# First edge layer of a four-layer graph network: its first gathers, equality matrices and boundary sums placed into the node pass's last steps

**Profile.** One profiled execution on the slowest core, in us unless ns is written; L12 is line 12 of the kernel. 1 busy time (PEld: TensorE's weight loads), 2 busy tenths in 40 slices (PEclk: granted clock), 3 DMA queues, 4 the chain that ended last, 5 costly groups with the idle time before them and its releaser, 6 DMA issues.

```text
span 3023.8 us, 29980 instructions
## 1 busy us (share of the span) xinstructions
PE 2344.2 (78%) x9660; PEld 1235.1 (41%) x9660; DVE 1855.1 (61%) x3783; ACT 1323.0 (44%) x1975; POOL 1130.3 (37%) x829
## 2 busy tenths in 40 slices
PE   5779999999999645999426666745999889568877
PEld 2345555555555422545212111213444654245455
DVE  3378898898989862243674343463555647827754
ACT  2798888888885430121042222310211113256544
POOL 1363636455465806330244655632111020043322
PEclk8899999999999777999757888877999789679989
DMA  7214333433333216432554555572111021132211
GB/s 205 84 60 123 95 108 96 121 96 107 111 106 95 61 34 175 120 85 85 168 171 132 142 143 158 154 198 82 41 41 41 28 54 28 54 101 64 71 49 52
DMA packets 212760, 297.93 MB, mean 99 GB/s; under 512 B 98580, under 2 KB 98950, under 8 KB 211257
## 3 DMA queue, kind: packets, MB, share of 16 engines
q1 hardware_dynamic: 107696, 213.63, 23.6%
q0 software_dynamic: 104960, 82.99, 11.0%
HBM read 171.39 MB, written 160.48 MB: 110 GB/s over the span
## 4 chain that ended last, share of the span: by engine, by line
PE 40%; DVE 23%; issue 11%; ACT 11%; POOL 6%; DMA 6%; SPq 2%; DVEq 0%; POOLq 0%; ACTq 0%
PE bank L1793 9%; PE bank L849 5%; POOL arena L1428 4%; ACT RD L416 3%; PE bank L2339 3%; DVE st L527 3%; PE bank L829 2%; PE bank L291 2%; POOL arena L941 2%; DMA arena<-y_table,ids 2%; DVE lst L887 2%; PE bank L292 2%; PE bank L2222 2%; ACT arena L469 2%; PE bank L284 1%
## 5 line engine op out<-in xcount | busy, mean ns | idle before, releaser
L941 POOL DMA_INDIRECT arena<-x_table,idd x120 | 151.5, 1263 | 696.5 <-DVE arena L2006 165.0
L284 PE MATMUL bank<-arena 128*125 128x512 f32 x640 | 288.0, 604 | 41.3 <-DMA arena<-x_cols 23.9
L1793 PE MATMUL bank<-arena 128*125 128x512 f32 x640 | 294.5, 617 | 0.7 <-ACT arena L857 0.7
L1428 POOL DMA_INDIRECT arena<-y_table,ids x180 | 229.1, 1273 | 157.9 <-DMA y_table<-arena 105.8
L857 ACT ACTIVATE arena<-bank 128x500 f32<-128x500 f32 (+1 forms) x210 | 115.0, 588 | 382.4 <-PE bank L829 243.9
L300 PE MATMUL bank<-arena 128*125 128x512 f32 x640 | 280.1, 595 | 1.6 <-ACT arena L393 1.6
L1477 PE MATMUL bank<-arena 125*125 125x512 f32 x360 | 203.4, 698 | 99.9 <-DMA arena<-y_table,ids 95.8
L661 POOL TENSOR_TENSOR arena<-arena,rowv 125x512 f32<-125x512 f32 x80 | 106.8, 1369 | 463.0 <-PE bank L292 167.1
L1637 DVE SCALAR_TENSOR_TENSOR arena<-arena,v,bank 125x512 f32<-125x512 f32 x180 | 134.5, 747 | 201.6 <-PE bank L1477 193.0
L1529 ACT ACTIVATE bank<-arena 125x512 f32<-125x512 f32 x180 | 107.9, 601 | 277.2 <-DVE arena L1637 272.2
L849 PE MATMUL bank<-arena 128*125 128x512 f32 x480 | 210.9, 598 | 6.8 <-DVE arena L1347 6.8
(11 more groups left out here) (392 smaller groups left out, 4813.5 us busy)
## 6 DMA issues: line engine op xcount, KB each, us to landing
y_table<-arena SPq DMA_DIRECT2D x36, 896.0 KB
p_table<-arena SPq DMA_DIRECT2D x25, 896.0 KB
z_table<-arena SPq DMA_DIRECT2D x25, 896.0 KB
x_table<-arena SPq DMA_DIRECT2D x25, 896.0 KB
arena<-x_cols SPq DMA_DIRECT2D x20, 1000.0 KB, 6.2
arena<-x SPq DMA_DIRECT2D x20, 896.0 KB
out<-arena SPq DMA_DIRECT2D x20, 896.0 KB
x_by_src<-arena SPq DMA_DIRECT2D x5, 896.0 KB
```

Source lines behind the costliest of these rows:

```text
L284: i = nc.tensor.matmul(b[0:P, :], xT[:, k, j * P:(j + 1) * P], W1r[:, k, :], start=k == 0, stop=k == KC - 1)
L941: nc.gpsimd.indirect_dma_start(out=dst, out_offset=None, in_=table, in_offset=bass.IndirectOffsetOnAxis(ap=idx, axis=0), bounds_check=limi ...
L1428: nc.gpsimd.indirect_dma_start(out=V1[0:P, t, :], out_offset=None, in_=Yd[i % 2], in_offset=bass.IndirectOffsetOnAxis(ap=ids[:, 2, t:t + 1 ...
L1793: i = nc.tensor.matmul(b[0:P, :], fT[:, k, j * P:(j + 1) * P], W[:, k, :], start=k == 0, stop=k == KC - 1)
```

**Old kernel.**

| What | us |
|---|---|
| Median of three runs | 3021.21 (3017.95 to 3030.62) |
| The profiled execution, its own time | 3025.61 |
| Its span in the trace | 3023.8 |
| PE busy | 2344.2 (78%) |
| DVE busy | 1855.1 (61%) |
| ACT busy | 1323.0 (44%) |
| POOL busy | 1130.3 (37%) |

**Reference program.**

```
def sage_conv(x, edge_index, W_l, b_l, W_r):
    src, dst = (edge_index[0], edge_index[1])
    msgs = x[src]
    agg = jax.ops.segment_sum(msgs, dst, num_segments=x.shape[0])
    cnt = jax.ops.segment_sum(jnp.ones((msgs.shape[0],), x.dtype), dst, num_segments=x.shape[0])
    agg = agg / jnp.maximum(cnt, 1.0)[:, None]
    return agg @ W_l.T + b_l + x @ W_r.T
h = jax.nn.relu(sage_conv(x, edge_index, W1_l, b1, W1_r))
return sage_conv(h, edge_index, W2_l, b2, W2_r)
...
x = _layernorm(x + _L0_gnn_ref(x, edge_index, ...), axis=-1)
x = _layernorm(x + _L1_gnn_ref(x, ..., edge_weight, src, dst, 10), axis=-1)
x = _layernorm(x + _L2_gnn_ref(x, src, dst, ...), axis=-1)
x = _layernorm(x + _L3_gnn_ref(x, edge_attr_4, edge_attr_32, edge_index, ...), axis=-1)
```

**Modification.** The end of the first phase (the barrier `end_phase` after the node pass) is taken out on all engines. Parts of the first edge layer move into the last steps:

- POOL starts the 20 x gathers when the tables of the node pass are stored and the records are there. Its first p group waits for `C["xg"]`, the next two for `C["o"]`, and the target rows for `C["out"]`, each of the last group.
- Step 21 (`BUILD0`): ACT makes the diagonal keys, tile by tile, into five pieces (`diag0`); PE multiplies them by ones ahead of its transposes `c_x`; DVE builds Sd and Md ahead of its output additions. PE's `c_o` waits until DVE has read the five banks.
- Step 22 (`ENDS0`): DVE makes `Bd`, PE does the boundary sums ahead of `c_o`, DVE moves them out ahead of its output additions, and SP copies the rows of Sd. PE's `c_o` waits for bank 7.
- Step 23: SP copies the boundary sums to `V0x`.
- The first weight is loaded by SP at the end of step 20, the second behind the last store of out. PE waits for the node pass's last evacuations before its first job.
- The node pass's buffers are relaid, so that the rows gathered first lie over buffers of stages A and B.

```diff
@@ -80,21 +80,20 @@
         Z = [at(4096 + G4 * i, [TG, D], P) for i in range(2)]
-        T = [at(8192 + G4 * i, [TG, D], P) for i in range(2)]
-        U = at(12288, [TG, D], P)
-        X3 = [at(14336 + G4 * i, [TG, D], P) for i in range(2)]
-        O = at(18432, [TG, D], P)
-        xT = at(20480, [KC, GR])
-        PB = at(22480, [TG, D], P)
-        hT, tT, x3T = (at(24528 + 2000 * i, [KC, GR]) for i in range(3))
-        xgT = at(30528, [3, GR])
+        PB, xT, hT = at(8192, [TG, D], P), at(10240, [KC, GR]), at(12240, [KC, GR])
+        T = [at(14336 + G4 * i, [TG, D], P) for i in range(2)]
+        U = at(18432, [TG, D], P)
+        X3 = [at(20480 + G4 * i, [TG, D], P) for i in range(2)]
+        O = at(24576, [TG, D], P)
+        tT, x3T = (at(26624 + 2000 * i, [KC, GR]) for i in range(2))
+        xgT = at(30624, [3, GR])
         sq = xgT
-        g1T = at(32028, [2, GR])
-        f1T, n1T, gateT = at(33028, [P]), at(33153, [GR]), at(33653, [GR])
-        earlier = at(34153, [1250], P).bitcast(mybir.dt.uint8)
-        w2x4 = at(35403, [2, D])
-        WM0, maps, ones4 = at(36427, [128]), at(36555, [M_END, 128]), at(37579, [P])
-        wleft, wrep = at(18432, [4, 128]), at(18944, [2, P])
+        g1T = at(32124, [2, GR])
+        f1T, n1T, gateT = at(33124, [P]), at(33249, [GR]), at(33749, [GR])
+        earlier = at(34249, [1250], P).bitcast(mybir.dt.uint8)
+        w2x4 = at(35499, [2, D])
+        WM0, maps, ones4 = at(36523, [128]), at(36651, [M_END, 128]), at(37675, [P])
+        wleft, wrep = at(24576, [4, 128]), at(25088, [2, P])
         st = sb("st", [P, 4, TG, 6])
@@ -214,6 +213,7 @@
                 k = st_.end
+            return k
 
@@ -251,7 +251,7 @@
 
-        def pe_step(pe, st_, s, par):
+        def pe_step(pe, c, st_, s, par):
             nL, nC = s - LAG["L"], s - LAG["C"]
@@ -366,9 +366,20 @@
                 out_rows("a_o2", 2)
+            if isinstance(s, int) and s == BUILD0:
+                pe.wait_ge(NR_sb, st_.count("b_f", 4))
+                pe_build(pe, c, diag0, 1)
+            if isinstance(s, int) and s == ENDS0:
+                pe.wait_ge(NR_sb, st_.count("c_o"))
+                pe.wait_ge(bn0, 1)
+                pe_boundaries(pe, c, Bd[:, :], lambda t: V0[:, t, :], D, lambda g: e0_x[g].full(16 * TG))
             if hL:
...
                 rows_T("c_x", X3[par], True)
+            if isinstance(s, int) and s == BUILD0:
+                pe.wait_ge(R_sb, EG)
+            if isinstance(s, int) and s == ENDS0:
+                pe.wait_ge(B_sb, 1)
             if hC:
@@ -416,6 +427,12 @@
 
+            if isinstance(s, int) and s == BUILD0:
+                act.wait_ge(rec_done, 2)
+                for t in range(ET):
+                    i = nc.scalar.activation(diag0(t // TG)[:, t % TG, :], ident[0:P, 0:P], ACT.Identity,
+                                             scale=RD[:, t, Q_DST:Q_DST + 1])
+                i.then_inc(s_end, 1)
             if has(s, "B"):
@@ -503,7 +520,7 @@
 
-        def dve_step(dve, records, st_, s, par):
+        def dve_step(dve, c, st_, s, par):
             nB, nL, nC, nS = (s - LAG[k] for k in "BLCS")
@@ -582,6 +599,9 @@
                 finish(C, "sc", "rt", "rc", nS, 3)
+            if isinstance(s, int) and s == ENDS0:
+                link(dve, c, nc.vector.reciprocal(v20[:, 8, :], RD[:, :, Q_CNT]))
+                dve_boundary_weights(dve, c, Bd[:, :], 0, RD[:, :, Q_DST], None, bn0)
             if has(s, "L"):
@@ -607,7 +627,7 @@
             if isinstance(s, int) and s == NG - 2:
-                dve_records(dve, records)
+                dve_records(dve, c)
             if has(s, "A"):
@@ -627,6 +647,10 @@
                                                ALU.mult).then_inc(A["sc"], 1)
+            if isinstance(s, int) and s == BUILD0:
+                dve_build(dve, c, 0, RD[:, :, Q_DST], Sd, Md, None)
+            if isinstance(s, int) and s == ENDS0:
+                dve_b_evac(dve, c, BF0, D)
             if has(s, "C"):
@@ -959,7 +983,11 @@
 
-        diag = at(AR - ET * P, [ET, P], P)
+        BUILD0, ENDS0 = NG + 1, NG + 2
+
+        def diag0(g):
+
+            return at(14336 + GR * g if g < 4 else 26624, [TG, P], P)
         ones = sb("ones", [P, P])
@@ -1053,7 +1081,9 @@
             dve.wait_ge(dstep, c.d)
-            nc.vector.tensor_tensor(dg[:, :, :], spread(ident[0:P, 0:P], ET), b3(key, P), ALU.mult).then_inc(s_end, 1)
+            if dg is not None:
+                nc.vector.tensor_tensor(dg[:, :, :], spread(ident[0:P, 0:P], ET), b3(key, P),
+                                        ALU.mult).then_inc(s_end, 1)
             for g in range(EG):
@@ -1088,7 +1118,7 @@
                 b = r_open(pe, c)
-                nc.tensor.matmul(b[0:P, 0:GR], ones[:, :], dg[:, g * TG:(g + 1) * TG, :].rearrange("p t f -> p (t f)"),
+                nc.tensor.matmul(b[0:P, 0:GR], ones[:, :], dg(g).rearrange("p t f -> p (t f)"),
                                  start=True, stop=True).then_inc(R_ps, 1)
@@ -1105,13 +1135,13 @@
 
-        W1l, W2l = at(0, [KC, D]), at(4096, [KC, D])
-        V0x = at(6144, [ET, D], P + 2)
+        W1l, W2l = at(0, [KC, D]), at(14336, [KC, D])
+        V0x = at(4096, [ET, D], P + 2)
         V0 = V0x[0:P]
...
         FT0 = [at(32768 + 2000 * k, [KC, GR]) for k in range(2)]
-        BF0, b1row = at(36768, [D], NB), at(37280, [D], P)
+        BF0, b1row = at(37800, [D], NB), at(37280, [D], P)
 
@@ -1151,13 +1181,8 @@
         def sp_L0(sp, c):
-            sp.wait_ge(phase_end, 4 * c.ph)
-            for dst, src in ((W1l, w_l1), (W2l, w_l2)):
-                sp.dma_start(dst, src).then_inc(w0_in, 16)
-            sp.wait_ge(bn0, 1)
-            sp_segment_ends(sp, Sx, Sd)
+            sp.dma_start(W2l, w_l2).then_inc(w0_in, 16)
             sp.dma_start(b1row, b1_row[0].partition_broadcast(P)).then_inc(b1_in, 16)
-            sp_ext(sp, V0x, BF0, 1)
             for g in range(EG):
@@ -1245,8 +1270,12 @@
                 gather(V0[:, t, :], x, idd[:, 1, t:t + 1], e0_x[t // TG])
-            for g in range(3):
-                parts(g)
+            pool.wait_ge(C["xg"], 3 * NG)
+            parts(0)
+            pool.wait_ge(C["o"], 4 * NG)
+            parts(1)
+            parts(2)
+            pool.wait_ge(C["out"], 32 * NG)
             targets(0)
@@ -1265,7 +1294,7 @@
 
-        def pe_L0(pe, c):
+        def pe_L0(pe, c, node):
             def moved(n):
@@ -1286,12 +1315,12 @@
                 rows(hi - 1)
-            assert c.r == R0 and c.t == 0
-            pe.wait_ge(bn0, 1)
-            pe_boundaries(pe, c, Bd[:, :], lambda t: V0[:, t, :], D, lambda g: e0_x[g].full(16 * TG))
+            assert c.r == R0 and c.t == 0 and c.b == 1
             pe.wait_ge(w0_in, 16 * 2)
...
             pe.wait_ge(v_ext, 32)
+            pe.wait_ge(NT_sb, node["t"])
+            pe.wait_ge(NR_sb, node["r"])
             run(0, 2 * EG)
@@ -1320,8 +1349,6 @@
             mean = v20[:, 8, :]
-            link(dve, c, nc.vector.reciprocal(mean, RD[:, :, Q_CNT]))
-            dve_boundary_weights(dve, c, Bd[:, :], 0, RD[:, :, Q_DST], None, bn0)
             b2row = spread(row(R_L0B2), TG)
@@ -1331,7 +1358,6 @@
 
-            dve_b_evac(dve, c, BF0, D)
             for kind, g in JOBS0:
@@ -1432,7 +1458,7 @@
         def pe_L1(pe, c):
-            pe_build(pe, c, diag1, 2)
+            pe_build(pe, c, lambda g: diag1[:, g * TG:(g + 1) * TG, :], 2)
             pe.wait_ge(R_sb, c.r)
@@ -2648,31 +2674,35 @@
                     sp_records(sp)
+                if isinstance(s, int) and s == ENDS0:
+                    sp.wait_ge(bn0, 1)
+                    sp_segment_ends(sp, Sx, Sd)
+                if isinstance(s, int) and s == ENDS0 + 1:
+                    sp_ext(sp, V0x, BF0, 1)
                 if has(s, "A"):
...
                     sp_records_back(sp)
+                    sp.dma_start(W1l, w_l1).then_inc(w0_in, 16)
             node_steps(sp, step)
             c = Counts()
-            c.ph, c.r = 1, EG
+            c.r = EG
             sp_L0(sp, c)
-            c.ph = 2
+            c.ph = 1
             sp.wait_ge(phase_end, 4 * c.ph)
             sp_L1(sp, c)
+            c.ph = 2
+            sp_L2(sp, c)
             c.ph = 3
-            sp_L2(sp, c)
-            c.ph = 4
             sp_L3(sp, c)
...
         def _(pe):
-            node_steps(pe, lambda st_, s, par: pe_step(pe, st_, s, par))
             c = Counts()
-            end_phase(pe, c)
-            pe_build(pe, c, diag, 1)
-            pe_L0(pe, c)
+            node = node_steps(pe, lambda st_, s, par: pe_step(pe, c, st_, s, par))
+            pe_L0(pe, c, node)
             end_phase(pe, c)
@@ -2685,7 +2715,6 @@
             c.r = EG
-            end_phase(act, c)
             act_L0(act, c)
@@ -2731,9 +2760,6 @@
             node_steps(dve, step)
-            end_phase(dve, c)
-            dve.wait_ge(C["out"], 32 * NG)
-            dve_build(dve, c, 0, RD[:, :, Q_DST], Sd, Md, diag)
             dve_L0(dve, c)
```

(3 more changed lines are left out.)

**Forecast.** Bound by a chain of waits at the hand-over to the first edge layer; PE's first job 40.0 us earlier takes the profiled 3025.6 to 2985.6 us, less 4.4 to the median: 2981 us, range 2972 to 3001.

**After the run.** The edit saved 1.3% of the run time.

The changed kernel took 2983.41 us (median of four runs, 2978.86 to 2992.28) where the kernel before took 3025.64 on the same chip: ratio 0.9865 [0.9841, 0.989]. Forecast were 2981 us, 2972 to 3001. The profiled execution is the longest of the four, 2992.28 us with a span of 2990.5. The start of PE's first job was forecast for 1146.5, and that is where it is. But one term of the sum, the landing of the second weight, was 4.2 us too small, and an accident hid it, as the rows show.

A forecast was written before the change was run, and what follows sets the result against it.

The forecast's parts named there:

- Bound: First edge layer: jobs are bound by PE (138.93 of 140 us busy), so their end follows from when PE starts them.
- Gathers free: POOL's 20 x gathers under the node pass: last row lands near 1097.5, wanted at 1111.7, 14.2 us to spare, no cost.
- Moved, at no cost: Hand-over: p groups, target rows, first weight, barrier and DVE's single diagonal instruction move or go without costing time.
- ACT's diagonal: Step 21: 20 diagonal-key instructions at 0.37 us each, 7.4 us; delay costed at nothing, at the upper price 2 us.
- Equality on DVE, +0.3 us: Step 21: five groups of 1.31 us, 6.6 us in DVE's 8.48 us idle gap, delay PE's output products 0.3 us.
- The node pass ends 4.6 us later: Step 22: boundary sums (8.8 us) and evacuation (1.5 us) ahead of the output products move its end from 1124.4 to 1129.0.
- The second weight's landing: Behind the last output store: issued at 1136.7, lands 9.7 us later (ends 6.2 and 12.9), releasing PE's first job.
- The sum: PE's first job starts at 1146.5 instead of 1186.5, 40.0 us earlier, giving 2981 us; chance 0.72.
- What is late next is the second weight, 16 us behind everything else: Hand-over after the change: the second weight is what PE's first job waits for, 16 us behind all else.
- Half clock: Rival: PE runs the boundary sums at 1.2 GHz, 18.2 us instead of 8.8, 9.4 us back, 2990 us; chance 0.18.
- held by DVE: Rival: DVE shuts POOL out of writing descriptors, sums end 27 us later, gain shrinks to 13 us, 3008; chance 0.07.
- The blocked queue: Rival: late x rows hold PE's queue and the node pass; at 6 us per gather 73 us late, 3054; chance 0.03.

The follow-up runs named there:

- evac_early: The weight_early kernel, with ACT emptying the first job's four banks between the last square root and the last scalings: 2972.81 us, ratio 0.9821.
- weight_early: The changed kernel with the second weight issued in step 22, ahead of the last output stores: 2977.53 us, ratio 0.9848.
- gathers_late: The changed kernel with POOL's x gathers held until the last gated rows of step 22: 3029.95 us, ratio 1.0007.
- p_after_weight: The changed kernel with POOL's second and third p group held until both weights have landed: 2991.19 us, ratio 0.9865.

**Why the prediction was right, and where it was not.**

- **Bound: right.** 140 us of jobs stayed full (139.44 busy), and the start moved by 36.6 us where the medians moved by 42.2 and 39.2. Of the further start that the early weight brings, the medians show only part: 13.7 of 22.5 to 24.5 us in evac_early, 5.9 of 17.9 in weight_early; whether the rest is scatter is not shown.
- **Gathers free: right on PE's side, wrong on the DMA's.** Twenty issues took 30.9 us and ended nineteen us before the sums, and gathers_late shows that the gain rests on this cover. But the p gathers, listed under "Moved, at no cost", were not free (below).
- **ACT's diagonal: right in effect.** 5.90 us for 20, 0.295 each where 0.37 was taken from the row.
- **Equality on DVE, +0.3 us: right.** Groups 1.31 us apart; the addition started 1.2 us after the transposes ended (1086.41 + 2.71), 1.9 before: no delay.
- **"The node pass ends 4.6 us later": path right, size nearly right (3.8), one sentence wrong.** The sums did take 8.78 us at clock 1.00, and the last addition, held by PE's products behind them, ended 16.5 us after the last gate (17.3 forecast, 12.7 before), the same in all six traces that have the sums at this place and the rows in time. But "the store of out that used to hold DVE there has landed by then" failed. The store is issued 3.6 us after the last gate, as before, with four gathers of 0.25 MB beside its 1 MB, takes up to 8.1 us, and lands just when the sums let the first product through. So two delays of nearly one length run side by side and do not add up: with the sums elsewhere (five kernels) the store alone has the last addition end at 15.4 to 16.0 us. That the p gathers slow the store is read from traces with and without them; no run moved that group alone.
- **The second weight's landing: mis-sized.** 9.7 us taken, ends 6.2 and 12.9; measured 13.9 and 14.6, above the upper end. This is the one term of the sum that failed in size. The row that was chosen had a store ahead, but no gathers beside it; the estimate by bytes (12.9) was the better one, and p_after_weight gives 9.5 without them. The Trainium skill (DMA: Bandwidth & Descriptors, Queues, rings and completion order) has a DMA engine take turns between queues with work, and by this the forecast named the upper end, 3 us later: the trace agrees, at 4.2 us later than the forecast took.
- **The sum: right by an accident.** The place gives 36.6 us, not 40.0: 4.2 too little for the weight, 0.8 too much for the pass. The profiled execution showed 1146.51 all the same since its node pass ended 3.35 us sooner. Two slips in the range change nothing: its worst gain is 31.8 by its own terms, not 31.5, and the bounds lie some 2 us outside what the terms give.
- **"What is late next is the second weight, 16 us behind everything else": right, not to the end.** Taking it away moved PE's first product by 21.1 us, the first row product by 17.9; ACT's queue behind the scalings held the difference, which evac_early gave back by place.
- **Rivals.** Half clock did not come: 8.78 us in both executions. Gathers were not held by DVE: with DVE busy 26.46 of the 30 us from 1070 to 1100, issues took 1.21 us, a few up to 1.69. The lock that the Trainium skill (SBUF — State Buffer, Who interferes with whom) states for some DVE forms cost at most those 0.5 us apiece. The blocked queue came in gathers_late alone.

**What to carry to other kernels.**

When a barrier goes, price not only the engines but the transfers that now run side by side: here the gathers beside a load cost 4.4 us, on the very wait that sets the hand-over, and a store with four beside it landed 3 us later, which would have set the end of the node pass had the sums not held it as long. When two such delays run side by side, taking one away gives back only the difference. Read a moved piece from a landmark close ahead of it, not from the start of the span, or one execution's luck confirms a wrong sum. And look behind the last wait for the queue that comes next: issuing the weight early moved the first row product by 17.9 us, and by 22.5 once ACT emptied the first job's banks ahead of its own old work.

**What the runs showed of the hardware.**

- By the start of the addition that waits for it, a 1 MB store landed 5.2 us after its issue with no gathers beside it (two traces), and 7.9 to 8.4 us with four gathers of 0.25 MB begun 0.65 us ahead of it (five traces in which the addition waited for it alone). A 1 MB load took 8.1 to 9.5 us when issued in step 22 (four traces), 9.5 and 10.1 behind the last store without p gathers beside it, 12.8 to 15.5 with eight of them.
- What idle time costs PE: the same 64 products took 7.38 us after 2.25 us of idle time, and 8.78 and 10.10 after 23.3 and 24.0, 10.37 after 7.65, so not in the order of its length. From 1146.60 to 1150.00, at the start of the changed kernel's first job, the granted clock was 0.59, mostly the lower level (1.2 GHz of 2.4).
- Forty sums took 8.78 us right behind gates, 11.06 and 11.23 after 5.2 and 5.9 us of idle time.
